# Expert up product with the weights stationary, and closing zero matmuls of one column

## The diff under test

`up` now takes a 128 x 128 piece of W1 as the stationary operand and the 128 turned rows as the moving one, for each of four pieces of the hidden dimension and two of the input. The product so comes out turned, straight into the bank from which ScalarE reads, and `across`, its semaphores and the copy of the hidden rows are gone. VectorE copies the expert's W1 into `w1c`, two tiles ahead, so that the address of the stationary operand is fixed. Apart from this, the zero matmuls that close the counts and the sums (they add nothing) write one column in place of the whole width.

```diff
             def hidden(j, u):        # ScalarE
                 e = act.value_load(te[0:1, bass.ds(j, 1)], min_val=0, max_val=NE - 1)
-                act.wait_ge(s_hT, j + 1)
+                act.wait_ge(s_h1, j + 1)
...
-            def hidden(j, u):        # VectorE
-                dve.wait_ge(s_h1, j + 1)
-                dve.tensor_copy(h1[:, u, :], bank[2 + u][:, :]).then_inc(s_h1c, 1)
+            def weights_of(j, u, free):
+
+                e = dve.value_load(te[0:1, bass.ds(j, 1)], min_val=0, max_val=NE - 1)
+                if free is not None:
+                    dve.wait_ge(s_h1, free)
+                dve.tensor_copy(w1c[:, u, :, :], w1s[:, bass.ds(e, 1), :, :].rearrange("p a h f -> p (a h) f")).then_inc(s_w1c, 1)
 
             def group(g, first, last):
                 for k in range(XB):
                     j = XB * g + k
-                    if not (last and k == XB - 1):
-                        hidden(j + 1, (k + 1) % 2)
+                    if not (last and k >= XB - 2):
+                        weights_of(j + 2, k % 2, j + 1)
                     result(j, k % 2, k, None if first else XB * before + k + 2)
...
             def up(j, u):
 
-                e = pe.value_load(te[0:1, bass.ds(j, 1)], min_val=0, max_val=NE - 1)
                 pe.wait_ge(s_xtc, j + 1)
-                for h in range(H):
-                    last = pe.matmul(bank[2 + u][:, :], xtT[:, u, h, :], w1s[:, bass.ds(e, 1), h, :].rearrange("p a f -> p (a f)"), start=h == 0, stop=h == H - 1)
+                pe.wait_ge(s_w1c, j + 1)
+                for k in range(FK):
+                    for h in range(H):
+                        last = pe.matmul(bank[4 + u][:, k * TT:(k + 1) * TT], w1c[:, u, h, k * 128:(k + 1) * 128], xtT[:, u, h, :],
+                                         start=h == 0, stop=h == H - 1)
                 last.then_inc(s_h1, 1)
-
-            def across(j, u):
-                pe.wait_ge(s_h1c, j + 1)
-                for k in range(FK):
-                    last = pe.transpose(bank[4 + u][:, k * TT:(k + 1) * TT], h1[:, u, k * 128:(k + 1) * 128], ident[:, :])
-                last.then_inc(s_hT, 1)
...
                     down(j, u, None if first and k < 2 else j - 1)
-                    if not (last_group and k == XB - 1):
-                        across(j + 1, 1 - u)
...
                 if side or w == NW - 1:
-                    pe.matmul(bank[u % 2][:, 0:GROUPS * PW], zeros[:, 0:128], nought(GROUPS * PW), start=False, stop=True).then_inc(s_cnt, 1)
+                    pe.matmul(bank[u % 2][:, 0:1], zeros[:, 0:128], nought(1), start=False, stop=True).then_inc(s_cnt, 1)
                 if w == last_of(b):
-                    pe.matmul(sums_of(b), zeros[:, 0:12], nought(sums_of(b).shape[1]), start=False, stop=True).then_inc(s_s4, 1)
+                    pe.matmul(sums_of(b)[:, 0:1], zeros[:, 0:12], nought(1), start=False, stop=True).then_inc(s_s4, 1)
```

More of the change, by code:

```diff
@@ L263, in gnn_ffn_program @@
         assert r.at <= after
-        r = Region(after)
-        h1 = r("h1", [TT, 2, F], F32)
+        r = Region(ohR_at)
+        w1c = r("w1c", [128, 2, H, F], F32)
         assert r.at <= hT_at
@@ L462, in gnn_ffn_program @@
         s_h1c = sem("s_h1c")
-        s_hT = sem("s_hT")
-        s_hTc = sem("s_hTc")
+        s_w1c = sem("s_w1c")
         s_y = sem("s_y")
@@ L1069, in hidden @@
                                           bias=b1T[:, bass.ds(e, 1), k:k + 1].rearrange("p a b -> p (a b)"))
-                last.then_inc(s_hTc, 1)
+                last.then_inc(s_h1c, 1)
             act.wait_ge(s_slot, 1)
@@ L1192, in group @@
                     j = XB * g + k
-                    if not (last and k == XB - 1):
-                        hidden(j + 1, (k + 1) % 2)
+                    if not (last and k >= XB - 2):
+                        weights_of(j + 2, k % 2, j + 1)
                     result(j, k % 2, k, None if first else XB * before + k + 2)
-            hidden(0, 0)
+            dve.wait_ge(s_slot, 1)
+            dve.wait_ge(s_w1, 16)
+            weights_of(0, 0, None)
+            weights_of(1, 1, None)
             group(0, True, False)
@@ L1264, in up @@
             def up(j, u):
-                e = pe.value_load(te[0:1, bass.ds(j, 1)], min_val=0, max_val=NE - 1)
                 pe.wait_ge(s_xtc, j + 1)
-                for h in range(H):
-                    last = pe.matmul(bank[2 + u][:, :], xtT[:, u, h, :], w1s[:, bass.ds(e, 1), h, :].rearrange("p a f -> p (a f)"), start=h == 0, stop=h == H - 1)
-                last.then_inc(s_h1, 1)
-            def across(j, u):
-                pe.wait_ge(s_h1c, j + 1)
-                for k in range(FK):
-                    last = pe.transpose(bank[4 + u][:, k * TT:(k + 1) * TT], h1[:, u, k * 128:(k + 1) * 128], ident[:, :])
-                last.then_inc(s_hT, 1)
+                pe.wait_ge(s_w1c, j + 1)
[3 more added lines that the diff above has]
+                                         start=h == 0, stop=h == H - 1)
+                last.then_inc(s_h1, 1)
             def down(j, u, free):
                 e = pe.value_load(te[0:1, bass.ds(j, 1)], min_val=0, max_val=NE - 1)
-                pe.wait_ge(s_hTc, j + 1)
+                pe.wait_ge(s_h1c, j + 1)
                 if free is not None:
@@ L1302, in experts_pe @@
             up(0, 0)
-            across(0, 0)
             group(0, True, False)
```

## The program it belongs to

```python
for l in range(5):
    edge_fea = concatenate([edge_attr[:, 3:] @ ew1[l], edge_attr[:, 0:3] @ ew2[l]], axis=-1)
    msg = norm[:, None] * (h[row] + edge_fea)
    agg = segment_sum(msg, col, num_segments=n)
    h = relu(concatenate([h, agg], axis=1) @ mlp_w[l] + mlp_b[l])
    ...                                    # batch norm, relu but in the last layer
x = x + h
x_flat = layernorm(x)                      # 3125 x 256
topk_vals, topk_idx = top_k(x_flat @ Wg + bg + bias, 2)     # of 8 experts
combine = (one_hot(topk_idx, 8) * softmax(topk_vals)[..., None]).sum(axis=1)
h = relu(einsum('td,edh->teh', x_flat, W1) + b1)            # W1: 8 x 256 x 512
y = einsum('teh,ehd->ted', h, W2) + b2                      # W2: 8 x 512 x 256
out = x + einsum('ted,te->td', y, combine)
```

## The kernel as it stood

| what | value |
|---|---|
| median of the timed runs | 1654.35 us |
| the profiled execution's own time | 1655.17 us |
| its span | 1653.5 us |
| TensorE (PE) busy, mean granted clock | 87% of the span, 0.933 |
| VectorE (DVE) busy | 42% |
| ScalarE (ACT) busy | 24% |
| GpSimd (POOL) busy | 10% |
| up product, line 1269 | 224 matmul instructions, 109.3 us |
| down product, line 1284 | 448 matmul instructions, 106.1 us |
| VectorE in the expert loop, per tile | copy of the hidden rows (128 x 512) 0.69 us, bias 0.42 us, scaling 0.36 us |
| ScalarE in the expert loop, per tile | turned rows 0.38 us, hidden rows four of 0.37 us, 1.14 us together |
| GpSimd in the expert loop | scatters of 1.59 us that begin at 1520.29, 1523.75 and 1527.85 us, gathers of 0.98 us |

### One profiled run, no edit

The page is one execution under the profiler, slowest core; times in us unless marked ns, Lnnn a source line. Parts: engine busy times, 40 slices in busy tenths (PEclk is TensorE's granted clock), DMA queues, the critical chain, the costliest instruction groups (busy, mean ns, idle before and its releaser), DMA issues.

```text
span 1653.5 us, 24522 instructions
## 1 busy us (share of the span) xinstructions
PE 1441.5 (87%) x8528; PEld 802.4 (49%) x8529; DVE 688.7 (42%) x1699; ACT 400.1 (24%) x1140; POOL 166.7 (10%) x146
## 2 busy tenths in 40 slices
PE   2566578898888999999999999999999764999996
PEld 2455344444434444444544444444544433666664
DVE  6989777777735311032101411032101556333332
ACT  1320244343331410032100410032100330333332
POOL 1000000000000000000000000000000004466663
PEclk9876789999999999999999999999999876999998
DMA  6144000000000000000000000000004380233333
GB/s 112 65 148 162 1 1 1 1 2 1 1 14 1 14 1 1 0 1 14 0 1 0 14 1 1 0 1 14 1 0 102 108 256 13 49 64 63 64 64 41
DMA packets 49290, 57.77 MB, mean 35 GB/s; under 512 B 14063, under 2 KB 41345, under 8 KB 48928
## 3 DMA queue, kind: packets, MB, share of 16 engines
q1 hardware_dynamic: 38432, 41.67, 8.8%
q0 software_dynamic: 10752, 14.69, 5.5%
HBM read 42.36 MB, written 13.99 MB: 34 GB/s over the span
## 4 chain that ended last, share of the span: by engine, by line
PE 77%; DVE 12%; ACT 4%; issue 4%; DVEq 1%; DMA 1%; POOL 1%; SPq 0%; POOLq 0%; ACTq 0%
PE bank L769 39%; PE bank L837 12%; PE bank L1269 6%; PE bank L1284 6%; ACT at L1742 3%; PE bank L1876 3%; PE bank L735 2%; PE bank L1275 1%; PE bank L1818 1%; DVE ohL L1540 1%; PE bank L775 1%; PE bank L1874 1%; PE bank L1800 1%; PE bank L1261 1%; DVE ohS L1649 1%
## 5 line engine op out<-in xcount | busy, mean ns | idle before, releaser
L769 PE MATMUL bank<-at,m 125*128 125x500 fp8e4 (+1 forms) x3500 | 689.4, 354 | 6.6 <-issue 3.5
L769 PEld LDWEIGHTS bank<-at,m 125*128 125x128 f16 x3500 | 315.7, 98 | 356.1 <-issue 38.7
L782 DVE TENSOR_TENSOR aggT<-bank,dinvB 128x500 f32<-128x500 f32 (+1 forms) x70 | 43.4, 622 | 480.5 <-PE bank L775 480.3
L837 PE MATMUL bank<-aggT,wcur 128*128 128x500 f32 (+1 forms) x280 | 117.6, 543 | 0.0
L740 ACT ACTIVATE m<-bank,dinvP 125x128 f16<-125x128 f32 x200 | 55.8, 379 | 225.1 <-PE bank L735 225.1
L1269 PE MATMUL bank<-w1s,xtT 128*128 x224 | 109.3, 611 | 0.1
L1284 PE MATMUL bank<-w2s,h1T 128*128 x448 | 106.1, 380 | 1.4 <-ACT h1T L1068 1.4
L1019 POOL DMA_INDIRECT out_rows<-ytb,rowS x56 | 88.8, 1586 | 84.8 <-issue 61.8
L1003 POOL TENSOR_TENSOR idJ<-idJ,wts 125x1400 f32<-125x1400 f32 x2 | 8.0, 4004 | 873.6 <-DVE idJ L1159 873.6
L1068 ACT ACTIVATE h1T<-bank,b1T 128x128 f32<-128x128 f32 x224 | 63.9, 368 | 109.8 <-PE bank L1275 109.8
L1284 PEld LDWEIGHTS bank<-w2s,h1T 128*128 128x128 f32 x448 | 80.8, 190 | 10.8 <-issue 2.2
(11 more groups left out here) (338 smaller groups left out, 1506.2 us busy)
## 6 DMA issues: line engine op xcount, KB each, us to landing
slrow<-sl_dram SPq DMA_DIRECT2D x26, 512.0 KB, 5.0
w1s<-in_L_ffn_W SPq DMA_DIRECT2D x1, 4096.0 KB, 13.8
w2s<-in_L_ffn_W SPq DMA_DIRECT2D x1, 4096.0 KB, 14.4
xin<-in_x SPq DMA_DIRECT2D x1, 2800.0 KB
x<-in_x SPq DMA_DIRECT2D x1, 2800.0 KB
out_rows<-x SPq DMA_DIRECT2D x1, 2800.0 KB
xn_dram<-xn SPq DMA_DIRECT2D x1, 2800.0 KB
wcur<-in_L_gnn_mlp_w SPq DMA_DIRECT2D x5, 512.0 KB, 3.9
```

Of the source, the lines that this page charges most:

```text
L769: pe.matmul(agg_bank(l, g)[:, 0:w], m[:, s, k, h * 128:(h + 1) * 128], at_block(q)[:, s, :], start=s == 0 and k == 0, stop=False)
L837: last = pe.matmul(lin_bank(l, j, q)[:, 0:w], wcur[:, k, j * 128:(j + 1) * 128], src_k, start=k == 0, stop=k == 2 * H - 1)
```

## Forecast, written ahead of the run

The prediction took TensorE to bound the expert stage. From 1654 us it subtracted 24 us for the expert loop and 5 us for the closing zero matmuls, giving 1625 us, range 1616 to 1642.

## On the chip

The kernel now needs 1.8% less time.

| what | before | after |
|---|---|---|
| median | 1653.78 us | 1622.60 us (1620.18 to 1627.32) |
| ratio, 95% interval | | 0.9824 (0.9810 to 0.9837), some 29 us less |
| span of the profiled execution | 1653.5 us | 1619.4 us |
| TensorE's mean granted clock | 0.933 | 0.935 |

The median of before is over four executions (1650.03 to 4884.65 us); the ratio compares fast executions alone and leaves out the one of 4884.65 us. Fifteen later ones took 1651.0 to 1655.13 us, median 1653.2. The two profiled spans lie 34 us apart and the ratio says 29 us, so the traces are used for the sizes of parts, and the ratio for the whole.

The account below looks back on a forecast made before the run.

Parts of the forecast that it names:

- TensorE bounds the expert loop, and the four turns hold it for 0.44 us a tile: Expert loop: removing the four turns of hidden rows frees TensorE for 0.44 us a tile, 24.6 us over 56 tiles.
- the tiles follow each other with no gap: Expert loop: TensorE's 56 tiles run without idle time between them, in rounds of about 4.11 us.
- The up product stays about as long, since the loads overlap: Expert loop: 16 load and matmul pairs at 109 ns make about 1.75 us, against 1.72 us; net gain 0.42 us a tile.
- The rival with loads in series: Up product: non-overlapping 190 ns loads make 3.04 us, ending at about 1698 us; slower by over 2% given 0.05.
- VectorE and GpSimd keep pace: Expert loop: VectorE stays well under the new 3.7 us round; GpSimd, scatters 3.46 us apart, keeps pace narrowly.
- the price of the copy: Expert loop: VectorE's W1 copy, twice the elements of the old 0.69 us copy, takes perhaps 1.3 us.
- The rival in which GpSimd, slowed by VectorE's longer copies, holds the round near 4.1 us: Expert loop: slowed GpSimd keeps the round near 4.1 us and the time near 1649 us; no chance of its own.
- The closing zero matmuls give 5 us: Closing matmuls of counts and sums: 38 cut to one column save 0.15 us each, about 5 us.
- TensorE is nearly full in that stage: Counting stage: TensorE has almost no idle time, a ground for the 0.15 us saved per closing matmul.

## Afterwards

### Why the prediction was right

It said 1625 us, 29 us less than before, and 1622.6 us was measured, some 29 us less by the ratio. The main cause is the one that it named: four turns a tile, which held TensorE for 0.44 us, are gone, and the up product takes nearly as long as before. With the turns put back alone, 24 us of the 29 us are lost again. The total came closer than its parts, which is in part luck.

**TensorE bounds the expert loop, and the four turns hold it for 0.44 us a tile.** Right in the rounds, and this is the main cause of the measured outcome. With the turns put back alone on top of the change, as work that nobody waits for, the round went from 3.73 to 4.17 us and the kernel from a ratio of 0.9824 to one of 0.9970 against the kernel before, about 24 us. The new up product alone took 1630.6 us, 22 to 23 us less than before. That the tiles follow each other with no gap does not hold at the start of the loop. Before, TensorE waited 0.79 us there for VectorE's copy of the hidden rows, and behind a wait of 4.26 us for the first gathered rows its granted clock was 0.50 from 1405 to 1410 us, the lower of its two levels (1.2 GHz, not 2.4). After, the first two rounds are 3.0 us shorter, and they stay so with the turns put back. This part was in no term of the sum; how much of it is the shorter chain and how much the clock is not shown.

**The up product stays about as long, since the loads overlap.** Right. The prediction did not take the listed 190 ns of a float32 load as its price, but the pace of the placing matmuls (33 in 3.60 us, 109 ns each), and forecast about 1.75 us. The up product took 1.78 us for 16 pairs, against 1.72 us for the 4 wide instructions before. That difference of 0.06 us is why the round gained 0.38 us (4.11 to 3.73) rather than the 0.42 us that was summed. The rival with loads in series asked for 3.04 us and 1698 us in all. With the products cut to 64 columns, 32 pairs took 3.52 us: 110 ns a pair at 64 columns as at 128. Had a load of that length stood in series with the matmul, the pair would have grown with the columns. Wider pairs say the same: one of 256 columns takes 216 ns (the down product, 8 in 1.73 us) and one of 512 takes 430 ns (the up product before, 4 in 1.72 us). The time doubles with the columns, which leaves no room for a load in series.

The Trainium skill's page "TensorE: Matmul & The Clock Gate", section "LDWEIGHTS (loading the stationary operand)", prices a load by its columns divided by 1.2, in ns, which is an estimate of 107 ns for 128 columns. The measured 110 ns a pair of 64 columns agrees with it; at 128 columns the moved columns alone would take 108 ns, an estimate of half the 216 ns of 256 columns. The same page, section "The mechanism", says in its list of what overlaps that loads overlap with matmuls in flight only when their row groups differ; its opening paragraph also names loads into a background weight buffer. Here every load and matmul uses all 128 rows, and by the paces above the loads do overlap, so the rule by row groups does not hold for them, and the measurement decides.

**VectorE and GpSimd keep pace.** Right in its outcome; the price of the copy was over-estimated. It was put at 1.3 us from the old copy of 512 elements (0.69 us out of PSUM); the copy of 1,024 elements from SBUF to SBUF took 0.69 us. The nearest row had another source, and its price by the element did not carry over. The Trainium skill's page "VectorE: DVE Perf Modes", section "Mode 2×_2P — use both read ports for one tensor", says that a float32 copy with both sides in SBUF can move two elements a cycle; the equal time for twice the elements agrees. GpSimd, two of whose scatters began 3.46 us apart before, fits into 3.73 us: from 1420 to 1590 us it was busy for 123.1 of 170 us, and down, up and row turns fill TensorE's round. The rival in which GpSimd, slowed by VectorE's longer copies, holds the round near 4.1 us did not come true, though some of its scatters did become longer (below).

**The closing zero matmuls give 5 us.** Right in direction, a little low. With them alone the kernel took 1644.5 us, a ratio of 0.9959 (0.9945 to 0.9973), or about 7 us. There are 39 of them (32 for the counts, 7 for the sums) and not 38. The 32 fell from 442 to 176 ns, and the counting stage from 286.6 to 280.6 us in the full change. Listed durations so fell by some 10 us over the 39, while about 7 us came off the kernel, 0.17 us for each; the 0.15 us that was assumed for each of 38 makes 5.7 us, which was rounded down to 5. They stand directly before a copy that ScalarE makes of the counts, and VectorE waits in its turn for ScalarE's work behind that copy: 67.4 us in all before and 61.2 us after, which is the size of the counting stage's gain. That TensorE is nearly full in that stage is too strong: from 190 to 450 us it was busy for 220 of 260 us, and it waited there up to 3.6 us at a time for VectorE.

The errors had opposite signs, and that is luck. The rounds of the expert loop gained 20 us (53 rounds, 217.8 to 197.9 us) where 24 us was summed, the start of the loop gave 3 us that no term held, and the closing matmuls gave about 7 us in place of 5.

### What to carry to other kernels

Price a change of tile shape by the start-to-start pace of a run of instructions of the same type and width that already stands in the trace, not by the listed duration of a load: 190 ns was listed and 110 ns paid. Where a product is followed by turns of its result, making the other operand stationary removes the turns, and in float32 it costs about nothing down to 128 moving columns; at 64 columns the same product took twice as long (3.52 against 1.78 us). An accumulation group's closing matmul that adds nothing can be one column wide; where another engine waits for it, a good part of the time by which it is shorter comes off the path (here about 7 of 10 us).

### What the runs showed of the hardware that was not expected

**A W1 copy of VectorE holds back a scatter of GpSimd that starts inside it.** In the round shown of the kernel after, the copy at 1504.32 started behind the scatter of 1504.30, and the scatter took 1.59 us; the copy at 1507.41 was under way when the scatter of 1507.73 began, and the scatter took 1.84 us. The earlier in such a copy of 0.69 us the scatter begins, the longer it takes. In the same kernel:

```profile
1455.26 0.69 DVE L1190 COPY w1c<-w1s 128x1024 f32 x1 [0.65 <-PE bank L1275]
1455.45 1.97 POOL L1018 DMA_INDIRECT out_rows<-ytb,rowS  x1 [0.44 <-issue]
```

Begun 0.19 us into the copy it takes 1.97 us, and 0.32 us into it 1.84 us: both end 2.16 us after the copy's start, as if the scatter could not begin its work before 0.57 us of the copy had passed (an estimate, 2.16 less 1.59). The kernel with the turns put back shows both orders too:

```profile
1507.45 1.59 POOL L1018 DMA_INDIRECT out_rows<-ytb,rowS  x1 [1.05 <-issue]
...
1507.70 0.69 DVE L1190 COPY w1c<-w1s 128x1024 f32 x1 [1.08 <-PE bank L1275]
...
1511.31 0.69 DVE L1190 COPY w1c<-w1s 128x1024 f32 x1 [0.50 <-issue]
...
1511.64 1.83 POOL L1018 DMA_INDIRECT out_rows<-ytb,rowS  x1 [1.32 <-issue]
```

The old copy of the same 0.69 us, whose source is PSUM, does not do this. In the kernel before:

```profile
1565.08 0.69 DVE L1188 COPY h<-bank 128x512 f32<-128x512 f32 x1 [0.79 <-PE bank L1269]
1565.12 1.59 POOL L1019 DMA_INDIRECT out_rows<-ytb,rowS  x1 [0.94 <-issue]
```

Over the whole kernel the mean scatter went from 1586 to 1702 ns. It cost nothing here, as GpSimd is not what the round waits for. A copy can also be the one held back, by a gather. In the kernel after, six copies that started 0.61 to 0.71 us into a gather took 0.87 to 0.89 us in place of 0.69:

```profile
1450.68 1.06 POOL L1010 DMA_INDIRECT xtb<-xn_dram,rowG  x1 [0.30 <-issue]
...
1451.39 0.87 DVE L1190 COPY w1c<-w1s 128x1024 f32 x1 [0.51 <-issue]
```

The Trainium skill's page "SBUF — State Buffer", section "Who interferes with whom", says that a copy of VectorE in a mode with two ports and an operation of GpSimd take the shared ports for a whole instruction, the first to start holding the other off. The scatters that start second agree. The copy out of PSUM, which does not have both sides in SBUF, leaves them at 1.59 us. Copies that start second agree in part: those above were held off, but those that start within 0.3 us of a scatter's start keep their 0.69 or 0.70 us, so a scatter does not hold the ports for its whole length.

**The granted clock halved in one place in some profiles and not in others.** Behind the first layer's aggregation TensorE has a short idle stretch. In the profile before, the clock granted from 510 to 515 us was 0.50, the lower of its two levels (1.2 GHz, not 2.4) (columns: us, window, then busy us (x) of PE, PEld, DVE, ACT and POOL, PEclk, DMA share, GB/s):

```profile
510.00:515.00 5.00, 5.00 (x7) 2.02 (x6) 2.38 (x14) 0.00 (x0) 0.00 (x0) 0.50 0.01 3
```

After the change the same work ran at 1.00:

```profile
502.00:507.00 5.00, 5.00 (x12) 2.25 (x13) 3.42 (x18) 0.68 (x1) 0.00 (x0) 1.00 0.01 3
```

By the starts of the first products of that layer (509.41 to 515.73 us before, 501.87 to 505.33 us after) this is 2.9 us of the 34 us between the two spans. The kernel with the turns put back, whose code up to there is that of the full change, had a matmul of 1041 ns there where the full change had none above 583 ns in that group, so it is not the change that decides it; what does stays open.
